# Linear attention of one layer: values in four column groups, scores in two row groups, results turned back

**Profiler page.** The page is one execution under the profiler, slowest core; times in us unless marked ns, Lnnn a source line. Parts: engine busy times, 40 slices in busy tenths (PEclk is TensorE's granted clock), DMA queues, the critical chain, the costliest instruction groups (busy, mean ns, idle before and its releaser), DMA issues. The chain is left out here.

```text
span 920.4 us, 13836 instructions; the slowest of 8 cores (898.9 to 920.4 us)
## 1 busy us (share of the span) xinstructions
PE 804.0 (87%) x4613; PEld 573.0 (62%) x4613; DVE 559.8 (61%) x1425; ACT 436.6 (47%) x1022; POOL 241.4 (26%) x290
## 2 busy tenths in 40 slices
PE   4879899876989999969988998888788988987978
PEld 2436566555873366658865774478656756864757
DVE  4456667744446766625456884554568857755954
ACT  2357777416730166637647652200376603216942
POOL 1000000003215444543239740031396500000000
PEclk9665878997998999988999999688799998997999
DMA  4487999413113100031050301000512102200001
GB/s 139 133 233 240 258 325 322 136 27 114 47 57 114 48 2 2 1 140 46 1 179 19 87 18 41 0 1 2 132 57 78 34 1 88 70 4 0 2 26 35
DMA packets 32104, 75.05 MB, mean 82 GB/s; under 512 B 5009, under 2 KB 16289, under 8 KB 29730
## 3 DMA queue, kind: packets, MB, share of 16 engines
q1 hardware_dynamic: 32034, 74.16, 26.3%
HBM read 53.05 MB, written 21.10 MB: 81 GB/s over the span
## 5 line engine op out<-in xcount | busy, mean ns | idle before, releaser
L75 PE MATMUL bank<-parts 128*128 128x512 f32 (+1 forms) x346 | 144.0, 416 | 28.7 <-ACT arena L599 8.8
L76 PE MATMUL bank<-parts 128*128 128x512 f32 (+1 forms) x346 | 136.4, 394 | 0.0
L79 PE MATMUL bank<-parts 128*128 128x512 f32 (+1 forms) x346 | 136.0, 393 | 0.0
L1255 ACT ACTIVATE arena<-arena,small 128x512 f32<-128x512 f32 (+3 forms) x160 | 104.5, 654 | 65.6 <-DVE small L1242 65.3
L216 POOL TENSOR_TENSOR rstd<-var,mhalf 128x4 f32<-128x4 f32 (+1 forms) x15 | 14.5, 968 | 397.1 <-DVE var L202 397.1
L1242 DVE CUSTOM_DVE_ANT_0 arena<-bank,arena 128x512 f32<-128x512 f32 (+3 forms) x128 | 74.4, 583 | 52.7 <-PE bank L1229 45.5
L75 PEld LDWEIGHTS bank<-parts 128*128 128x128 f32 x346 | 67.6, 195 | 55.6 <-issue 23.6
L1287 PE MATMUL bank<-mats,arena 128*128 128x128 f32 x544 | 96.5, 312 | 1.5 <-ACT arena L1255 0.6
L1287 PEld LDWEIGHTS bank<-mats,arena 128*128 128x128 f32 x544 | 65.5, 155 | 38.2 <-issue 26.3
L79 PEld LDWEIGHTS bank<-parts 128*128 128x128 f32 x346 | 68.2, 197 | 14.3 <-DVE parts L681 0.5
L1301 DVE COPY arena<-bank 128x512 f32<-128x512 f32 (+2 forms) x112 | 70.3, 628 | 10.4 <-PE bank L1287 10.3
(11 more groups left out here) (316 smaller groups left out, 1500.2 us busy)
## 6 DMA issues: line engine op xcount, KB each, us to landing
shift<-arena SPq DMA_DIRECT2D x16, 1280.0 KB, 9.4
arena<-shift SPq DMA_DIRECT2D x16, 1024.0 KB, 10.1
arena<-in_l_w SPq DMA_DIRECT2D x68, 192.0 KB, 4.6
arena<-in_l_w SPq DMA_DIRECT2D x16, 514.0 KB, 6.2
arena<-in_l_w SPq DMA_DIRECT2D x9, 384.0 KB, 3.3
arena<-in_l_qk SPq DMA_DIRECT2D x8, 258.0 KB, 2.6
stacks<-in_stacks SPq DMA_DIRECT2D x1, 1280.0 KB
arena<-in_l_w SPq DMA_DIRECT2D x9, 128.0 KB, 2.0
```

The source lines that it names most:

```text
L75: pe.matmul(out, wh, xh, start=start, stop=False)
L76: pe.matmul(out, wl, xh, start=False, stop=False)
L79: return pe.matmul(out, wh, xl, start=False, stop=stop)
L1255: eng.activation(sc, sc, ACT.Exp, scale=-1.0, bias=self.at(self.stats, i), accum_out=self.sum_of(i)).then_inc(s.exp, 1)
```

**Timings so far.**

| what | before |
|---|---|
| time, median of 3 runs | 917.11 us (917.03 to 917.85) |
| the profiled execution: time | 922.33 us |
| the profiled execution: span of the slowest core | 920.4 us |
| spans of the 8 cores | 898.9 to 920.4 us |
| PE busy | 804.0 us (87%) |
| PEld (weight load) busy | 573.0 us (62%) |
| DVE busy | 559.8 us (61%) |
| ACT busy | 436.6 us (47%) |
| POOL busy | 241.4 us (26%) |
| granted TensorE clock, 609 to 624 us | 1.00 |
| granted TensorE clock, 638 to 646 us | 0.50 |

**Reference program.**

```python
vp = _ln(x, in_ln_w, in_ln_b) @ W_in
v, p = jnp.split(vp, 2, axis=-1)
q = softmax(heads(_ln(x, q_ln_w, q_ln_b) @ Wq + bq))      # over a head's 16 features
k = softmax(heads(_ln(x, k_ln_w, k_ln_b) @ Wk + bk))
k_prev = jnp.pad(k, ((0, 0), (0, 0), (1, 0), (0, 0)))[:, :, :l, :]
k = (1.0 - smear) * k + smear * k_prev
q, k = q / s, k / s
# mask: exp(-slope * distance) for heads 0 to 7, ones for heads 8 to 15
attn = jnp.tril(jnp.einsum('bhid,bhjd->bhij', q, k) * mask)
norm = 1.0 / (attn.sum(axis=-1) + 1e-5)
o = jnp.einsum('bhij,bhjd->bhid', attn * norm[..., None], v)
out = _ln(jax.nn.silu(p) * o @ W_out, out_ln_w, out_ln_b)
```

**Modification.** Heads are taken in four sets of four, one for each group of 32 rows; a set holds the even or the odd heads of one half. q is masked by the parity of the head alone (four tiles, all made ahead, and two with the decay of the block start). `scores(p)` now makes the scores of two heads from the 32 rows of each, in two banks. `av(k)` takes a head's values, spread to 32 columns with ones, as the stationary operand and the weights as 128 moving columns; the four heads of a set go to the four column groups of one bank. The carried state is added in the same bank, head by head, and is no longer masked. ScalarE evicts each set's bank, TensorE transposes the sets back into four banks. Of the sixteen weightings, ScalarE and GpSimd do four (pairs 3 and 7), VectorE twelve. The one columns are set by GpSimd. Columns of the weights are reordered on the host.

```diff
--- before.py
+++ after.py
+    SETS = 4
+    PAIRS = 8
+    COLS = 32
...
+    @staticmethod
+    def head(s, r):
+        return s // 2 * 8 + 2 * r + s % 2
...
+        ones = self.va.rearrange("p t (h d) -> p t h d", d=self.COLS)[:, :, :, 16:self.COLS]
+        for t in range(TB):
+            last = eng.memset(ones[:, t], 1.0)
+        last.then_inc(s.ones, 1)
...
-        for n in range(3):
-            self.mask(eng, n)
-        eng.tensor_tensor(self.qd.rearrange("p (t i) -> p t i", t=TB), self.qt[:, 0, :].rearrange("p (t i) -> p t i", t=TB),
-                          self.from_start.unsqueeze(1).to_broadcast([P, TB, P]), ALU.mult).then_inc(s.decayed, 1)
-        for n in range(3, H):
-            self.mask(eng, n)
+        for n in (0, 2, 1, 3):
+            mark = m.mask[:, 1, 8 + n % 2:9 + n % 2]
+            eng.tensor_scalar(self.qm[:, n, :], self.qt[:, n // 2, :], mark, 1.0, ALU.mult, ALU.mult).then_inc(s.masked, 1)
+        eng.wait_ge(s.masked, 3)
+        for e in range(2):
+            eng.tensor_tensor(self.by_token(self.qd[:, e, :]), self.by_token(self.qm[:, e, :]),
+                              self.from_start.unsqueeze(1).to_broadcast([P, TB, P]), ALU.mult).then_inc(s.decayed, 1)
+        for k in range(4):
+            p, lane = self.by_act(k)
+            pt = self.weighed_slot(p, lane)
+            eng.wait_ge(s.w_act, k + 1)
+            eng.tensor_tensor(self.by_token(pt), self.by_token(pt), self.table[:, 8, :].unsqueeze(1).to_broadcast([P, TB, P]),
+                              ALU.mult).then_inc(s.w_pool, 1)
...
+    ORDER = (0, 2, 1, 3)
...
-        self.weigh(eng, 1)
         for half in range(2):
             self.states(eng, ch, half)
-        for n in range(2, H):
-            self.weigh(eng, n)
+        for p in range(1, self.PAIRS):
+            self.weigh(eng, p)
...
+    def heads(self, p):
+        return self.ORDER[p // 2], (2 * (p % 2), 2 * (p % 2) + 1)
+    def acts(self, p):
+        return p in (3, 7)
+    def by_act(self, k):
+        return (3, 7)[k // 2], k % 2
+    def weighed(self, p):
+        if self.acts(p):
+            return self.s.w_pool, 2 * sum(self.acts(x) for x in range(p + 1))
+        return self.s.w_dve, 2 * sum(not self.acts(x) for x in range(p + 1))
+    def score_bank(self, p, lane):
+        return self.m.bank[p % 3 * 2 + lane]
+    def weighed_slot(self, p, lane):
+        return self.pt[:, p // 2 % 2 * 4 + self.heads(p)[1][lane], :]
+    def weigh(self, eng, p):
+        if self.acts(p):
+            return
         s = self.s
-        eng.wait_ge(s.sc_ready, n + 1)
-        after(eng, s.av_ready, n - 1)
-        eng.tensor_tensor(self.pt[:, n % 2, :].rearrange("p (t i) -> p t i", t=TB),
-                          self.m.bank[4 + n % 2][:, :].rearrange("p (t i) -> p t i", t=TB),
-                          self.table[:, min(n, 8), :].unsqueeze(1).to_broadcast([P, TB, P]),
-                          ALU.mult).then_inc(s.weighed, 1)
+        which, lanes = self.heads(p)
+        eng.wait_ge(s.sc_ready, p + 1)
+        after(eng, s.av_ready, p // 2 - 1)
+        for lane, r in enumerate(lanes):
+            eng.tensor_tensor(self.by_token(self.weighed_slot(p, lane)), self.by_token(self.score_bank(p, lane)[:, :]),
+                              self.table[:, min(self.head(which, r), 8), :].unsqueeze(1).to_broadcast([P, TB, P]),
+                              ALU.mult).then_inc(s.w_dve, 1)
...
-        three = [v.rearrange("p (t c) -> p t c", t=self.PAST) for v in (new, m.bank[7 - half][:, 0:self.PAST * self.WIDE])]
-        ch.link(eng.tensor_tensor(three[0], three[1], self.own.unsqueeze(1).to_broadcast([P, self.PAST, self.WIDE]),
-                                  ALU.mult))
-        ch.link(eng.tensor_copy(self.state(half, 1), new[:, 0:self.WIDE]))
+        ch.link(eng.tensor_copy(new, m.bank[7 - half][:, 0:self.PAST * self.WIDE]))
...
-        eng.wait_ge(s.av_ready, H)
-        outs = [m.bank[t][:, 0:H * self.W].rearrange("p (h d) -> p h d", d=self.W) for t in range(TB)]
+        eng.wait_ge(s.flipped, 1)
+        outs = [m.bank[t][:, :].rearrange("p (h d) -> p h d", d=self.COLS) for t in range(TB)]
...
             last.then_inc(s.k_turned, 1)
-        eng.wait_ge(s.copied, 2 * self.GROUPS)
-        self.scores(eng, 0)
+            if half == 0:
+                eng.wait_ge(s.copied, 2 * self.GROUPS)
+                self.scores(eng, 0)
         self.scores(eng, 1)
+        eng.wait_ge(s.ones, 1)
+        eng.wait_ge(s.v_out, TB)
         for half in range(2):
             eng.wait_ge([s.k_dve, s.k_act][half], 1)
             for t in range(self.PAST):
+                values = self.va[:, t, half * 256:half * 256 + 256].rearrange("p (h d) -> p h d", d=self.COLS)
                 last = eng.matmul(m.bank[7 - half][:, t * self.WIDE:(t + 1) * self.WIDE],
-                                  self.ktok[:, half, t * P:t * P + P],
-                                  self.va[:, t, half * self.WIDE:(half + 1) * self.WIDE], start=True, stop=True)
+                                  self.ktok[:, half, t * P:t * P + P], values[:, :, 0:self.W], start=True, stop=True)
             last.then_inc(s.a_ready, 1)
-        for n in range(H):
-            self.av(eng, n)
-            self.scores(eng, n + 2)
-            if n == H // 2 - 1:
-                eng.wait_ge(s.state, 2)
-                eng.wait_ge(s.decayed, 1)
-                for t in range(1, TB):
-                    for half, q in enumerate((self.qd, self.qt[:, 1, :])):
-                        eng.matmul(m.bank[t][:, half * self.WIDE:(half + 1) * self.WIDE], q[:, t * P:t * P + P],
-                                   self.state(half, t), start=False, stop=False)
+        self.scores(eng, 2)
+        for k in range(self.SETS):
+            self.scores(eng, 2 * k + 3)
+            self.av(eng, k)
+            self.scores(eng, 2 * k + 4)
+        for k in range(self.SETS):
+            eng.wait_ge(s.evicted, k + 1)
+            for t in range(TB):
+                last = eng.transpose(m.bank[t][:, k * P:k * P + P], self.ot[:, k, t * P:t * P + P], m.mat("ident"))
+        last.then_inc(s.flipped, 1)
...
+    def scores(self, eng, p):
+        if p >= self.PAIRS:
             return
         s = self.s
-        eng.wait_ge(s.masked, n + 1)
-        after(eng, s.weighed, n - 1)
+        which, lanes = self.heads(p)
+        eng.wait_ge(s.masked, p // 2 + 1)
+        eng.wait_ge(s.smeared, which // 2 + 1)
+        if p >= 3:
+            eng.wait_ge(*self.weighed(p - 3) if not self.acts(p - 3) else (s.w_act, self.weighed(p - 3)[1]))
         for t in range(TB):
             at = slice(t * P, t * P + P)
-            last = eng.matmul(self.m.bank[4 + n % 2][:, at], self.kt[:, n // 8, at], self.qm[:, n % 4, at], start=True,
-                              stop=True)
+            for lane, r in enumerate(lanes):
+                rows = self.lane_rows(r)
+                last = eng.matmul(self.score_bank(p, lane)[:, at], self.kt[rows, which // 2, at], self.qm[rows, which, at],
+                                  start=True, stop=True)
         last.then_inc(s.sc_ready, 1)
-    def av(self, eng, n):
-        s, m = self.s, self.m
-        eng.wait_ge(s.weighed, n + 1)
-        if n == 0:
-            eng.wait_ge(s.smeared, 2)
+    def av(self, eng, k):
+        s, m, which = self.s, self.m, self.ORDER[k]
+        eng.wait_ge(*self.weighed(2 * k))
+        eng.wait_ge(*self.weighed(2 * k + 1))
+        if k < 2:
+            eng.wait_ge(s.state, 2)
+        else:
+            eng.wait_ge(s.evicted, k - 1)
+        bank, half, parity = m.bank[6 + k % 2], which // 2, which % 2
         for t in range(TB):
-            last = eng.matmul(m.bank[t][:, n * self.W:(n + 1) * self.W], self.pt[:, n % 2, t * P:t * P + P],
-                              self.va[:, t, n * self.W:(n + 1) * self.W], start=(n == 0), stop=(n == H - 1))
+            at = slice(t * P, t * P + P)
+            for r in range(4):
+                n = self.head(which, r)
+                eng.matmul(bank[self.lane_rows(r), at], self.va[:, t, n * self.COLS:(n + 1) * self.COLS],
+                           self.pt[:, k % 2 * 4 + r, at], start=(t == 0), stop=False)
+        eng.wait_ge(s.decayed, 2)
+        for t in range(1, TB):
+            at = slice(t * P, t * P + P)
+            for r in range(4):
+                rows, first = self.lane_rows(r), (2 * r + parity) * self.W
+                q = self.qd[rows, parity, at] if half == 0 else self.qm[rows, which, at]
+                last = eng.matmul(bank[32 * r:32 * r + self.W, at], self.state(half, t)[rows, first:first + self.W], q,
+                                  start=False, stop=(t == TB - 1))
         last.then_inc(s.av_ready, 1)
...
+        def evict(k):
+            eng.wait_ge(s.av_ready, k + 1)
+            eng.activation(self.ot[:, k, :], m.bank[6 + k % 2][:, :], ACT.Copy).then_inc(s.evicted, 1)
+        for k in range(4):
+            p, lane = self.by_act(k)
+            if k % 2 == 0:
+                if k:
```

(81 more changed lines are left out.)

**Outcome.** Change in run time: -1.0%.

| what | before | after |
|---|---|---|
| time, median of 4 runs | 917.48 us (917.03 to 920.40) | 909.53 us (907.76, 908.64, 910.43 and 984.30) |
| ratio after to before | | 0.990 (95% interval 0.9869 to 0.9932) |
| the profiled execution: time | 922.33 us | 908.64 us |
| spans of the 8 cores | 898.9 to 920.4 us | 897.2 to 906.7 us |
| first score to first closing sum, median of 8 cores | 33.7 us (33.7 to 34.1 on seven, 43.4 on core 3) | 25.7 us (25.0 to 26.4) |

The kernel is faster by 7.9 us (the interval of the ratio gives 6 to 12), and the stretch that the change rewrites is shorter by 8.0 us on the middle core. In what follows "the stretch" is the time from the first score product to the first of the closing sums, and "the opening" its part up to the first value product.

The account below looks back on a forecast made before the run. TensorE was taken as the bound from first value product to closing sums, 29.4 us; 12 scores, 4.4 values, 4.5 state and 1 last turns made 21.9, plus 1 to 2 waits: 7 us less, 910 us (905.5 to 915).

Parts of the forecast that it names:

- The value products: Value products turned round: 128 instructions of 32 weight columns at 34 ns each, 4.4 us in place of 15.8.
- The scores: 128 score instructions over 32 rows, side by side in pairs: counted at 12 us, with no row showing such pairs.
- the lower bound: Scores side by side in pairs take half of the 19.0 us at the old pace, 9.5 us.
- the products with the carried state: 96 small products where 24 stood, 34 to 60 ns each, 3 to 6 us added.
- The turn of the last results: Last turns on TensorE after the sets, put at 1 us in the sum.
- The tail: Last set: ScalarE copy, two GpSimd multiplications at up to 1.09 us, products, eviction and turn; about 5 us not hidden.
- The sum: TensorE's work after the change if it never waits, 21.9 us; waits add 1 to 2.
- The step that failed: the clock: Gaps between sets could drop TensorE to half its granted clock; held unlikely, as the work stays dense.
- The two prices given for a low clock: Half clock all through: 21.9 us become 40, plus waits, about 928 us; half of it at the low clock: 914.
- the second case: Half of TensorE's 21.9 us runs at the low clock, which gives 914 us.
- its chain of states and weightings: VectorE's chain falls to twelve weightings, 8.3 us, and some 3 us of states, which now open the first set.

**Why the prediction was right in its time and wrong in a step.**

**The time.** 910 us was forecast, 7 us less than before, and 909.5 us was measured. The main cause of the gain is that TensorE, which bounds the attention's heads, works on several narrow products at once. Between the first score and the closing sums the middle core takes 25.7 us in place of 33.7; this 8.0 us matches the kernel's 7.9 us, whose interval is 6 to 12. With the two kinds of product forced back (scores over all 128 rows, value products of one column group in a row) the kernel took 0.998 of its old time (0.994 to 1.001) and the stretch 33.2 us.

**The value products.** The prediction put 128 of them at 34 ns, 4.4 us in place of 15.8, from another stage's products of the same form. At the full clock they take just that, 32 in 1.09 us; in the profile of the slowest core 5.2 us, as the first set ran at half the clock. Two things make it: alone in its column group such a product takes 77 ns, with 32 weight columns, where one with 128 weight columns and as many moving columns takes 120; side by side it takes 34. Putting neighbours into one group costs 4.1 us. The Trainium skill says in "TensorEngine Tiling (Array Packing)", Key Properties, that different tiles of the array load weights and multiply in parallel. The trace agrees, with 77 to 34 ns for four column groups and 88 to 54 ns for two row groups.

**The scores.** The prediction had no row for two row groups side by side and counted 12 us, between 9.5 and 19.0. At the full clock they take 54 ns each, which would be 6.9 us, below the lower bound: the bound halved the old 148 ns per instruction, and a product over 32 rows takes only 88 ns by itself. In the profile they hold TensorE 10.7 us. With the scores alone taken over 128 rows the stretch takes 29.0 us, 3.3 more than with the change.

**State and tail.** 3 to 6 us were forecast for the products with the carried state, 3.9 were measured. The turn of the last results was put at 1 us and took 2.0. The tail was put at 5 us; from ScalarE's first copy of the last pair (617.41 us) to the closing sums (624.48) pass 7.1 us, with a wait of 1.5 us for GpSimd's two multiplications, 1.25 us each and not 1.09. The sum left out the twelve products that form the states (3.1 us here, 1.6 before) and the transposes of the second half of the keys (0.9 us), which now stand in the stretch.

**The step that failed: the clock.** The prediction summed TensorE's work at the full clock and named half the clock only as a risk, out of gaps between the sets and "unlikely, as the work stays dense". On the slowest core the gaps did no harm: the clock stayed at 1.00 from 612 us through a gap of 1.5 us. But from the first score on TensorE was busy 14.0 of 14.0 us at 0.50, and on no core was the clock up before 7.1 us, where the kernel before had it after 2.2 to 3.7 us. (On two cores a wait did harm: the clock rose at 7.1 us and fell again in a wait of 1.7 us for VectorE.) The opening, from the first score to the first value product, rose from 4.4 to 10.9 us, against 14.6 us won behind it. Part of that rise is only work moved ahead, as four pairs of heads, half of all scores, now stand there in place of two heads. The clock's share is shown by eight products of zeros in front, which brought it up: opening 8.0 us, 3.0 less, and stretch 22.1 in place of 25.7.

That the 32-row scores of the opening delay the rise is shown by scores over 128 rows in the same order: the clock was up after 2.5 to 4.7 us on all eight cores, and after 2.5 to 4.4 with the value products forced back too, against 7.1 to 13.9 us with the change alone. It isn't the whole rule. On one core of the kernel before, TensorE stayed at 0.50 through 19 us of unbroken 128-row work after the clock had fallen; why it fell there, and why cores with the same program differ, stays open. What the runs do show is that a TensorE that is always busy can be at half its clock, so the density of the work did not settle the question.

**Why the time came out all the same.** Partly by luck. The sum was 21.9 us: 12 for the scores, 4.4 for the values, 4.5 for the state, 1 for the last turns. On the slowest core these four took 10.7, 5.2, 3.9 and 2.0 us, 21.8 together, but about half of it at half the clock. At the full clock the scores would have been 6.9 us, so a price 5 us too dear covered the clock's loss of some 3.6 us and a tail 2 us too short. The two prices given for a low clock don't follow from the sum either. Twice 21.9 us is 43.8 and not 40; with half of the work at the low clock the sum grows by 11 us, to a time of about 921 and not 914. Something like the second case did occur, 13.9 of 26.4 us at 0.50 on the slowest core, and the kernel still took 909.5 us, because its scores cost 54 ns at the full clock and not the 94 that 12 us for 128 of them come to.

**VectorE.** The prediction said that its chain of states and weightings would open the first set. It does, at the end of that opening, which takes 10.93 us on every core. On the slowest core, at half the clock throughout, TensorE arrives there just in time and is busy for all of the 14 us; on six other cores, where its clock rose earlier, it waits for VectorE, 0.6 to 1.7 us, and 2.00 us with the zeros in front. But VectorE's chain hangs on products that TensorE gave it late, at half the clock, and so the zeros shortened it by 3 us.

**What to carry to other kernels.**

A product that uses 32 rows or 32 weight columns pays off twice: alone it took 88 or 77 ns where the full one took 120, and side by side 54 or 34. The second part is lost by a mere exchange of two loops, so issue neighbours to different groups. When narrow products replace wide ones, look at the granted clock of the stretch before and after, not only at how busy the engine is, and try wide filler in an idle gap in front if the clock is down there (it saved 3.6 us of this attention; at the kernel's end the gain was within the scatter). Read busy time, not the mean of one instruction, where products overlap.

**What the runs showed of the hardware that was not expected.**

- A TensorE that never pauses can stay at 0.50: 14 us from the first score of 32 rows on, on two cores; 26 us with the same scores one row group at a time, on five cores; but also 19 us with 128-row products on one core of the kernel before.
- With scores over 128 rows in the same places the clock was up 2.5 to 4.7 us after the first score, with those of 32 rows after 7.1 to 13.9 us.
- Once at 1.00 the clock held through the same narrow products for 22 us on six of eight cores; on the other two it fell once inside the stretch (25.2 and 23.3 us in place of 22.1), during or soon after a wait of 2.0 us.
- At the full clock a 128-column fp32 instruction alone in its group took 77 ns with 32 weight columns and 88 ns with 32 rows, and 120 ns with both full.
